# GRU over 256 steps: y in two parts of 96 and 32 columns, around the candidate

### What is the reference?

```python
# x: (32, 256, 256) = batch, time, channels; h0: (32, 256); all fp32
def step(H, xs):
    xz, xr, xh = xs                       # x @ Wxz.T + bxz, and so on
    Z = sigmoid(xz + H @ Whz.T + bhz)
    R = sigmoid(xr + H @ Whr.T + bhr)
    H_tilda = tanh(xh + R * H @ Whh.T + bhh)
    H_new = Z * H + (1.0 - Z) * H_tilda
    Y = H_new @ Whq.T + bhq
    return H_new, Y
out = x + transpose(scan(step, h0, ...))
```

### Which lines change?

In every step, y leaves the end of the step. Its first 96 columns stand between z and the candidate, its last 32 directly behind the candidate. The first Z piece moves from before the candidate to behind it, and the second R piece moves behind the part of the next r that uses z*h, where it is the last work of the step and so of the loop's turn. The split gives twice as many y instructions, with the same columns in all.

```diff
@@ -258,13 +260,21 @@
                     ps, cols = (r_ps if gate == R else c_ps)[:, o], slice(W * p, W * p + W)
                 return columns(ps, cols, wx_sb[:, gate], k, o, xt_sb[:, p, k])
 
-            def y_piece(p, k):
+            def y_piece(p, k, first=0, end=P):
 
                 for j in range(NQ):
                     half, step = divmod(j, CS)
-                    last = mm(y_ps[p][B * j:B * j + B, 0, 0:P], h_sb[:, k, CS * p + step], whq_sb[:, k, P * half:P * half + P],
+                    last = mm(y_ps[p][B * j:B * j + B, 0, first:end], h_sb[:, k, CS * p + step],
+                              whq_sb[:, k, P * half + first:P * half + end],
                               tile_position=(0, B * j))
                 return last
+
+            def y_step(t, q, s, first=0, end=P):
+                if s == 0:
+                    pe.wait_ge(s_seed_y, t + 1)
+                last = y_piece(q, s, first, end)
+                if s == CS - 1 and end == P:
+                    last.then_inc(s_y_ps, 1)
 
             def r_part(u, k, o, moving):
                 return columns(r_ps[:, o], slice(B * u, B * u + B), whr_sb, k, o, moving)
@@ -337,10 +347,9 @@
                         for k in range(K):
                             z_mm = columns(z_ps[p][:, 0], slice(W * o + B * s, W * o + B * s + B), whz_sb, k, o, old[:, k])
                     z_mm.then_inc(s_z_ps, 1)
+
+                    y_step(t, q, s, 0, Y1)
                     x_piece(q, N, pieces[1])
-                    if s == 0:
-                        pe.wait_ge(s_seed_z, t + 1)
-                    x_piece(q, Z, pieces[0])
 
                     for k in range(K):
                         pe.wait_ge(s_rh[k], t + 1)
@@ -349,21 +358,20 @@
                             if k == K - 1:
                                 c_mm.then_inc(s_c_ps[o], 1)
 
+                    y_step(t, q, s, Y1, P)
+                    if s == 0:
+                        pe.wait_ge(s_seed_z, t + 1)
+                    x_piece(q, Z, pieces[0])
                     x_piece(q, Z, pieces[1])
                     if s == 0:
                         pe.wait_ge(s_seed_r, t + 1)
-                    for piece in pieces:
-                        x_mm = x_piece(q, R, piece)
-                    if s == CS - 1:
-                        x_mm.then_inc(s_xt_used, 1)
+                    x_piece(q, R, pieces[0])
                     pe.wait_ge(s_zh, t + 1)
                     for k, o in AHEAD[(u + 1) % SLOTS]:
                         r_part((u + 1) % SLOTS, k, o, zh_sb[:, k])
-                    if s == 0:
-                        pe.wait_ge(s_seed_y, t + 1)
-                    y_mm = y_piece(q, s)
+                    x_mm = x_piece(q, R, pieces[1])
                     if s == CS - 1:
-                        y_mm.then_inc(s_y_ps, 1)
+                        x_mm.then_inc(s_xt_used, 1)
 
             pe.wait_ge(s_seed_y, T + 1)
             for k in range(K):
```

More of the change, by code:

```diff
@@ L23 @@
 WCOLS = 192
+Y1 = 3 * B
 AHEAD = [((1, 0),)] + [((0, 0), (1, 0), (1, 1))] * (SLOTS - 1)
```

### Where does the old version spend its time?

The page is one execution under the profiler, slowest core; times in us unless marked ns, Lnnn a source line. Parts: engine busy times, 40 slices in busy tenths (PEclk is TensorE's granted clock), DMA queues, the critical chain, the costliest instruction groups (busy, mean ns, idle before and its releaser), DMA issues.

```text
span 522.0 us, 96066 instructions
## 1 busy us (share of the span) xinstructions
PE 510.2 (98%) x44184; PEld 492.3 (94%) x44184; DVE 317.6 (61%) x1929; ACT 329.2 (63%) x1800; POOL 0.2 (0%) x4
## 2 busy tenths in 40 slices
PE   8499999999999999999999999999999999999997
PEld 7499999999999999999999999999999999999997
DVE  1266666666666666666666666666666666666665
ACT  2266666666666666666666666666666666666665
POOL 0000000000000000000000000000000000000000
PEclk9999999999999999999999999999999999999999
DMA  5111121111111111111221111111111111111111
GB/s 176 29 51 45 50 55 46 50 55 45 51 55 45 51 54 45 52 54 45 53 53 45 55 51 45 54 51 45 55 50 45 55 51 45 55 50 45 55 50 51
DMA packets 57735, 27.63 MB, mean 53 GB/s; under 512 B 6784, under 2 KB 56832, under 8 KB 57728
## 3 DMA queue, kind: packets, MB, share of 16 engines
q1 hardware_dynamic: 56880, 26.70, 18.4%
q10 hardware_dynamic: 848, 0.83, 0.5%
HBM read 18.98 MB, written 8.52 MB: 53 GB/s over the span
## 4 chain that ended last, share of the span: by engine, by line
PE 96%; issue 2%; DMA 1%; SPq 0%; DVE 0%; ACT 0%; ACTq 0%; DVEq 0%
PE r_ps L244 34%; PE c_ps L244 28%; PE z_ps L244 23%; PE y_ps L244 11%; DMA whq_sb<-in_whq_dram 1%; SPq L114 0%; SPq L115 0%; SPq L116 0%; SPq L112 0%; DVE u_sb L230 0%; DVE o_sb L212 0%; DVE h_sb L235 0%; ACT c_sb L189 0%; DVE rh_sb L225 0%; ACT r_sb L179 0%
## 5 line engine op out<-in xcount | busy, mean ns | idle before, releaser
L244 PE MATMUL c_ps<-xt_sb,wx_sb 128*32 128x64 f32 (+1 forms) x4104 | 172.8, 225 | 1.5 <-issue 1.5
L244 PE MATMUL z_ps<-xt_sb,wx_sb 128*32 128x64 f32 (+1 forms) x4104 | 163.3, 220 | 0.0
L179 ACT ACTIVATE r_sb<-r_ps 128x32 f32<-128x32 f32 x512 | 91.3, 198 | 106.1 <-PE r_ps L244 98.7
L225 DVE TENSOR_TENSOR rh_sb<-r_sb,h_sb 128x32 f32<-128x32 f32 x512 | 89.8, 192 | 85.3 <-ACT r_sb L179 81.1
L244 PE MATMUL z_ps<-h_sb,whz_sb 128*32 128x32 f32 x8192 | 123.9, 198 | 2.2 <-issue 2.2
L244 PE MATMUL c_ps<-rh_sb,whh_sb 128*32 128x32 f32 x8192 | 122.6, 198 | 2.2 <-issue 1.9
L244 PE MATMUL y_ps<-whq_sb,h_sb 128*32 128x128 f32 x2064 | 113.5, 279 | 0.3 <-DVE h_sb L235 0.3
L244 PEld LDWEIGHTS z_ps<-h_sb,whz_sb 128*32 128x32 f32 x8192 | 108.7, 110 | 2.4 <-issue 2.4
L244 PE MATMUL r_ps<-xt_sb,wx_sb 128*32 128x64 f32 (+1 forms) x4104 | 108.2, 219 | 0.0
L230 DVE SCALAR_TENSOR_TENSOR u_sb<-z_sb,c_sb 128x32 f32<-128x32 f32 x512 | 75.2, 188 | 53.5 <-ACT c_sb L189 53.5
L244 PEld LDWEIGHTS z_ps<-xt_sb,wx_sb 128*32 128x32 f32 (+1 forms) x4104 | 101.1, 110 | 0.0
(11 more groups left out here) (27 smaller groups left out, 359.3 us busy)
## 6 DMA issues: line engine op xcount, KB each, us to landing
xt_sb<-in_xt_dram SPq DMA_DIRECT2D x130, 64.0 KB, 1.8
xres_sb<-in_xr_dram SPq DMA_DIRECT2D x130, 64.0 KB, 1.8
out_dram<-o_sb SPq DMA_DIRECT2D x130, 64.0 KB, 1.6
wx_sb<-in_wx_dram SPq DMA_DIRECT2D x3, 256.0 KB, 3.4
whr_sb<-in_whr_dram ACTq DMA_DIRECT2D x1, 256.0 KB, 5.0
whz_sb<-in_whz_dram ACTq DMA_DIRECT2D x1, 256.0 KB, 5.1
whh_sb<-in_whh_dram ACTq DMA_DIRECT2D x1, 256.0 KB, 5.6
whq_sb<-in_whq_dram SPq DMA_DIRECT2D x1, 256.0 KB, 6.4
```

The source lines that it names most:

```text
L179: nc.scalar.activation(r_sb[:, o], r_ps[:, o, here], ACT.Sigmoid).then_inc(s_r[o], 1)
L225: nc.vector.tensor_tensor(rh_sb[:, k], r_sb[:, k], old[:, k], ALU.mult).then_inc(s_rh[k], 1)
L244: return nc.tensor.matmul(ps, weights, moving, start=start, stop=False, skip_group_check=True, **kw)
```

### How fast was the old version?

| | |
|---|---|
| median of three runs | 524.96 us |
| profiled execution, its own time | 523.88 us |
| span of its trace | 522.0 us |
| granted TensorE clock | 1.0 of full speed |
| TensorE busy | 510.2 us, 44184 matmul instructions |
| VectorE busy | 317.6 us |
| ScalarE busy | 329.2 us |

### What was expected?

TensorE was taken as the bound, busy 510.2 of 522.0 us. About 4 us for added instructions and 3.5 us for the later candidate made 7.5 us; with about half taken off, it forecast 529 us, range 521.5 to 535.5.

### What happened to the run time?

Slower: a run takes 1.4% more time than it did.

The changed kernel takes 533.19 us (532.21 to 533.65, 4 runs) beside 525.34 us for the kernel before on the same chip: ratio 1.0143, 95% interval 1.0123 to 1.0163. It's slower by 7.9 us, or 0.12 us in each of the 64 turns.

The account below looks back on a forecast made before the run.

Parts of the forecast that it names:

- slower by over 1%: Whole kernel: the likeliest of three outcomes at 0.43, against within 1% at 0.40 and faster by over 1% at 0.17.
- the later candidate: Step behind the jump: 0.17 us of y replaces 0.11 us of Z, candidate 0.055 us later, 3.5 us in 64 turns.
- the gap at the jump: Ahead of `r_ps<-u_sb`: 0.17 us read as a wait on VectorE's data, not the jump; it grows by 0.04 us.
- the same time seen from the other end: Behind the candidate: 0.04 us less covering work lengthens the jump's gap, taken as the candidate's delay again, so not added.
- 8 more instructions in each step: Every step: 32-column instructions take 9 ns, not the 7 saved; 0.016 us a step, about 4 us in 256 steps.
- the deduction: About half of 7.5 us taken off: long y instructions ahead of the candidate may bring its short ones to 8 ns.
- The strongest way to the other side: Candidate's instructions gain from running ahead in all steps (10 us), and the x piece hides the jump like y: 518 us.

### Why the kernel became slower, and what the prediction had right and wrong

**The main cause** is the order of the one step ahead of the loop's jump. With that step alone put back to its old order, and y still split in the other three, the kernel took 526.86 us beside 524.66 us; changed in all four it took 533.19 us beside 525.34 us. So 5.6 of the 7.9 us hang on it by these times, and 6.3 us (98 ns in each of 64 turns) by the step over the jump in the traces. They have two parts of nearly the same size:

- *The jump starts later.* From TensorE's first instruction of the jump to the next matmul it's 463 ns in all kernels, and nothing else ends that wait: VectorE's `u_sb`, which this matmul needs, was done 95 ns before it in the kernel before and 188 ns in the changed one. The sequencer reaches the jump by going through the instructions ahead of it (that it and not TensorE's work sets the time is read from the runs with one-column instructions), and y's 32 columns behind the candidate are 8 more of them. The jump starts 698 ns behind the candidate's start in place of 630, and 24 of the 68 ns are made good behind it: there the kernel before waited for VectorE's `h_sb` (weight load 53 ns behind its end), and the changed kernel doesn't. With 8 instructions of one column added to the kernel before at this place, and nothing else changed, the jump came at 697 ns, the step over it grew from 2009 to 2053 ns, and the kernel took 527.73 us beside 524.99; with 16, 764 ns, 2119 ns and 531.94 us. That is 44 ns per turn or 2.8 us (64 x 44 ns).
- *Work was moved out of idle time.* Before it issues the next step's first matmul TensorE stands idle for about 0.2 us under the jump, so that work between the candidate and the jump fills time that is lost anyway. The change takes the larger part of y out of it and puts it ahead of the candidate, where it delays the next tanh. y's 96 columns in place of a Z piece made the step over the jump 53 ns longer in the kernel with the old last step, whose preceding step was 51 ns shorter in return, as its candidate had no y ahead. The changed kernel lacks this return: 53 ns per turn, 3.4 us. The candidate's distance from its data agrees: it starts 73 ns behind the end of the first `rh_sb` in the kernel before and 126 ns in the changed one.

44 and 53 ns are 97 of the 98 ns by which the step over the jump grew.

**Right: slower, and inside the range.** The prediction was 529 us with a range of 521.5 to 535.5, and slower by over 1% as the likeliest of the three. The rise it forecast, 4.0 us, is about half of the 7.9 us measured.

**Right: the later candidate.** It was put at 0.055 us in each turn, 3.5 us; 53 ns were measured. The reason given, that `rh_sb` was just in time at the candidate behind the jump, agrees with the trace: the candidate's first weight load starts 53 ns behind the end of the first `rh_sb`, and in the changed kernel TensorE's own work keeps it from doing so (71 ns). What the prediction didn't see is that this is a loss only because the step ahead of the jump gives its y away too.

**Wrong: the gap at the jump.** This is the step that failed. The prediction read the 0.17 us ahead of `r_ps<-u_sb` as a wait for VectorE's `u_sb`, whose last part ended 0.10 us before it. The sequencer's records show a jump that ends 56 ns before the same matmul, in both kernels; the two ends happened to lie close together. The 8 instructions more ahead of the jump made it come 68 ns later, and the prediction had no term for that; it said that the wait may hide a part of the jump, without asking how much. By the wait for `u_sb`, 8 instructions of one column would have cost nothing, and they cost 2.7 us. From the wrong reading followed that the gap was "the same time seen from the other end" as the later candidate, and it wasn't counted. It is a second term, 44 ns per turn. A wait for VectorE did exist, one product later, for `h_sb`; it is why the first 24 ns of a later jump cost nothing.

**Mis-sized: 8 more instructions in each step.** They were put at 0.016 us a step, 4 us. With the split alone, y left at its old place, they cost just that, 14 to 16 ns a step. But in the changed kernel the three ordinary steps together grew by 5 ns a turn, 0.3 us, where the estimate gives 3.1 us (192 x 0.016). The reason offered for the deduction holds in part: behind y's 96 columns, 24 of the candidate's 32 instructions start within 188 ns, 8 ns each, against 212 ns before. The last of the 32 starts at 283 ns (282 before), as the first instructions of y's 32 columns go in between. So the sum of 7.5 us had 4 us for the added instructions where about 0.3 us was paid and nothing for the jump where 2.8 us was paid, and the half that was taken off happens to be near the first error; nothing in the rows gave its size, so that was luck. With the later candidate's 3.4 us the measured terms are 6.5 us; 6.6 us is what the turns show. The other 1.3 us lie in the first steps, ahead of the first candidate and outside the trace's span, and the prediction had no term for them.

**The strongest way to the other side** had the sequencer's running ahead in all steps and a jump hidden as well as before, 518 us (10 us less and 4 us more than 525 us are 519). The first half was seen in part. The second was wrong: before, the wait for `h_sb` left the jump some 24 ns that cost nothing, and in the changed kernel it comes 68 ns later.

My first theory after the result fell as well: that the x piece, 14 ns per instruction in place of y's 28, leaves the sequencer less lead at the jump. Nothing split, an x piece put last ahead of the jump gave 525.06 us and the 32-column part of r 524.52 us, beside 524.66. What stands last moved the jump by 28 and 12 ns, which the wait for `h_sb` took up almost whole; 8 and 16 more instructions moved it by 67 and 134 ns.

**Open:** why the changed kernel spends 1.3 us more outside its steady turns (the split alone also had more time outside its turns); and from what point on the sequencer's pace counts. The jump follows the start of the candidate's matmuls by 8.4 ns for each added instruction. From the end of the first `rh_sb` it comes 703 ns later in the kernel before and 824 ns in the changed one, and 53 of these 121 ns are the candidate's own delay, so a count that starts at the wait on `rh_sb` doesn't fit. The 53 ns were measured with the other three steps changed too, not by themselves.

### What carries over to other kernels?

In this kernel the loop's jump had its own path: it started when the sequencer reached it, while TensorE's last matmuls were still to be issued and VectorE's data weren't ready. Where such a jump ends a wait, count the instructions ahead of it: here each one added between the candidate and the jump cost 8.4 ns, with one column or with 32, once the 24 ns were used up that a wait for data behind the jump had covered. Work between the candidate and the jump filled idle time; moved ahead of the candidate it cost its full length. When data and jump end within 0.1 us of each other, read the sequencer's records before naming one, and then look at what the instructions behind the jump wait for.

### What did the runs show of the hardware?

- The jump takes TensorE's sequencer 463 ns, from its first register instruction to the next matmul, and this was the same within 1 ns (median of 62 turns) in all eight kernels of this study. Its COMPARE_BRANCH record alone lasts 208 ns. The Trainium skill (Advanced Engine Details and Errata, Control Flow Timing) gives about 108 ns for a compare-and-branch; the records here are nearly twice as long, and the measurement decides.
- A matmul instruction of one column with its weight load, set to one quarter of the array, costs the sequencer 8.4 ns (134 ns for 16). The Trainium skill (TensorE: Matmul & The Clock Gate, Wait — 56ns, not 53.3ns?) says that start-to-start never drops below about 25 ns however few the columns are. The ones here, which go to the four quarters in turn, don't agree with that: 16 of one column start within 129 ns, and the candidate's 32 instructions of 32 columns start within 282 ns.
- A weight load that waits for VectorE starts 53 ns behind the end of VectorE's instruction (median; the candidate's first load in every step of the kernel before, and the first load of `h_sb` behind its jump).
- Work that was moved ahead of the candidate didn't bring TensorE's last work ahead of the jump forward: its last matmul started 828 ns behind the candidate's start in the kernel before and 842 ns in the changed one, though y's 96 columns had gone and a Z piece of 64 had come. What sets this isn't shown; with an x piece last it was 941 ns, with the 32-column part of r last 904 ns, and the time was the same.
